# One in-order list per engine in place of slots, set-up on ScalarE, a bias in fp32r, and list places on GpSimd

## The diff under test

Each engine's steps of a pair stand in one list with the number of rounds by which each comes late; units of attention are entries like all others. Turning, copying out and the low parts are cut into one entry for each bank. The old lists had, for TensorE, (-8.25, tok_tile 0), (-7.5, 1), (-7.0, 2), (-3.0, turn_x), (-2.25, qk of the first half, both), (-1.0 and -0.5, values), (1.0 and 1.75, qk of the second half), (12.0 and 12.5, spread_rden), (14.75, project), (18.25, turn_x2), (18.75, logits), (23.0, ranks), in units after the pair's first. ScalarE's and SyncE's lists are put in the same form (not shown). The high parts of the patch, q, k and v weights are made on ScalarE, which no longer waits for GpSimd's set-up; the q, k, v weights load into other tiles, at the start. The projection's bias is a product of two fp32r rows (high and low). `places` moves from VectorE to GpSimd, with the sum over experts in three additions. In the second part the identity is kept from the first, and `got` is cleared on VectorE.

```diff
-            p_bias = sb("p_bias", [P, D])
-            one_rows = sb("one_rows", [P, T])
+            p_bias = sb("p_bias", [P, D], F32R)
+            pb_raw = sb("pb_raw", [1, D])
+            pb_hl = sb("pb_hl", [1, 2, D], F32R)
...
-            def walk(eng, body):
-
-
-                for i in range(-2, PAIRS + 3):
-                    body(i)
-
-            def keys(b, kt):
-
-                return b * N + kt * K0
+            def walk(steps):
+
+
+                first, last = min(late for late, _ in steps), max(late for late, _ in steps)
+                for i in range(first, PAIRS + last):
+                    for late, step in steps:
+                        if here(i - late):
+                            step(i - late)
...
+                sp.dma_start(qk_raw, wqk_t.rearrange("(c p) n -> p c n", p=P)).then_inc(qk_w_loaded, 16)
+                sp.dma_start(v_raw, wv_t.rearrange("(c p) n -> p c n", p=P)).then_inc(v_w_loaded, 16)
...
-                    sp.dma_start(p_bias[0:1, :], b_proj).then_inc(setup_moved, 16)
-                    sp.dma_start(one_rows[0:1, :], words(one_line[:, 0:T])).then_inc(setup_moved, 16)
+                    sp.wait_ge(dve_setup, 3)
+                    sp.dma_start(words(p_bias[0:2, :]), words(pb_hl[:])).then_inc(setup_moved, 16)
+                    sp.dma_start(words(one_rows[0:2, :]), words(one_line[:, 0:2 * T])).then_inc(setup_moved, 16)
                     sp.dma_start(p_w[:], wp_t.rearrange("(c p) n -> p c n", p=P)).then_inc(setup_moved, 16)
-                    sp.wait_ge(w_stage_free, 1)
-                    sp.dma_start(stage[:, 0:CT * D].rearrange("p (c n) -> p c n", c=CT),
-                                 wv_t.rearrange("(c p) n -> p c n", p=P)).then_inc(w_loaded, 16)
                     sp.wait_ge(pool_setup, 24)
...
+                def places(n):
+
+                    count = [n * (TILES + 9)]
+
+                    def step(ins):
+                        count[0] += 1
+                        ins.then_inc(places_own, 1)
+                        pool.wait_ge(places_own, count[0])
+
+                    pool.wait_ge(hot_made, n + 1)
+                    need(pool, listed, n * (16 * 2 * TILES))
+                    for k in range(TILES):
+                        step(pool.tensor_tensor(seen[k + 1][:T], seen[k][:T], hot_b[:T, k, :], ALU.add))
+                    pool.wait_ge(rank_read, n + 1)
+                    pool.tensor_copy(seen[0][:T], seen[TILES][:T])
+                    pool.tensor_copy(seen_b[:T], seen[TILES][:T])
+                    for j in range(2):
+                        last = pool.tensor_tensor(mine[:T, j], hot[:T, j], rank[:T], ALU.mult)
+                    step(last)
+                    step(pool.tensor_tensor(mine[:T, :, :, 0:4], mine[:T, :, :, 0:4], mine[:T, :, :, 4:8], ALU.add))
+                    step(pool.tensor_tensor(mine[:T, :, :, 0:2], mine[:T, :, :, 0:2], mine[:T, :, :, 2:4], ALU.add))
+                    step(pool.tensor_tensor(place[:T], mine[:T, :, :, 0], mine[:T, :, :, 1], ALU.add))
+                    step(pool.tensor_scalar(over[:T], place[:T], float(CAP), BIG, ALU.is_ge, ALU.mult))
+                    step(pool.tensor_tensor(place2[:T], place[:T], over[:T], ALU.add))
+
+                    pool.tensor_scalar(over[:T], valid[:T], -BIG, BIG, ALU.mult, ALU.add)
+                    for j in range(2):
+                        last = pool.tensor_scalar(start[:T, j], at_f[:T, :, j], float(SLOTS), None, ALU.mult)
+                    step(last)
+                    step(pool.tensor_tensor(place[:T], start[:T], place2[:T], ALU.add))
+                    step(pool.tensor_tensor(start[:T], place[:T], over[:T], ALU.add))
+                    pool.tensor_copy(place_i[:T], start[:T]).then_inc(place_made, 1)
+                    assert count[0] == (n + 1) * (TILES + 9)
...
-                    (23.5, lambda n: lists(n, 0)),
-                    (25.75, lambda n: lists(n, 1)),
-                    (30.75, lambda n: lists(n, 2)),
+                    (2, lambda n: places(n)),
+                    (2, lambda n: lists(n, 0)),
+                    (2, lambda n: lists(n, 1)),
+                    (2, lambda n: lists(n, 2)),
...
-                act.wait_ge(pool_setup, 24)
+                act.wait_ge(patch_w_loaded, 16 * 2)
+                act.activation(mel_wa[:MELS], stage[:MELS, :].rearrange("p (f d) -> p f d", f=TAPS),
+                               ACT.Copy).then_inc(mel_hi_made, 1)
+                act.activation(mel_wb[:MELS], stage[:MELS, :].rearrange("p (f d) -> p f d", f=TAPS),
+                               ACT.Copy).then_inc(mel_hi_made, 1)
...
+                x_hi(0, 0)
+                x_hi(0, 1)
+                act.wait_ge(qk_w_loaded, 16)
+                act.activation(qk_wh[:], qk_raw, ACT.Copy).then_inc(rest_hi, 1)
+                act.wait_ge(v_w_loaded, 16)
+                act.activation(v_wh[:], v_raw, ACT.Copy).then_inc(rest_hi, 1)
...
-                def places(n):
-
-                    step, c = chain(places_own, TILES + 5, n, 0)
-                    for k in range(TILES):
-                        step(dve.tensor_tensor(seen[k + 1][:T], seen[k][:T], hot_b[:T, k, :], ALU.add))
...
+                    (4, lambda n: residual(n)),
+                    (2, lambda n: clamp(n, 0)),
+                    (5, lambda n: weights(n)),
+                    (2, lambda n: soft(n, 0)),
+                    (4, lambda n: norm2(n)),
+                    (1, lambda n: front_a(n)),
+                    (1, lambda n: front_b(n)),
+                    (2, lambda n: clamp(n, 1)),
+                    (2, lambda n: clamp(n, 2)),
+                    (3, lambda n: divide(n)),
+                    (2, lambda n: soft(n, 1)),
+                    (1, lambda n: front_c(n)),
+                    (5, lambda n: read_ranks(n)),
+                    (2, lambda n: q_lo(n, 1)),
+                    (2, lambda n: soft(n, 2)),
+                    (2, lambda n: k_lo(n, 1)),
+                    (3, lambda n: scale_heads(n, (0,))),
+                    (2, lambda n: clamp(n, 3)),
+                    (3, lambda n: scale_heads(n, (1,))),
+                    (3, lambda n: scale_heads(n, (2,))),
+                    (1, lambda n: front_d(n)),
+                    (2, lambda n: soft(n, 3)),
+                    (2, lambda n: clamp(n, 4)),
+                    (1, lambda n: xt_lo(n, 0)),
+                    (1, lambda n: xt_lo(n, 1)),
+                    (2, lambda n: soft(n, 4)),
+                    (0, lambda n: n and x_lo(n, 0)),
+                    (2, lambda n: clamp(n, 5)),
+                    (3, lambda n: scale_heads(n, (3,))),
+                    (1, lambda n: q_lo(n, 0)),
+                    (2, lambda n: clamp(n, 6)),
+                    (2, lambda n: soft(n, 5)),
+                    (1, lambda n: k_lo(n, 0)),
+                    (2, lambda n: soft(n, 6)),
+                    (4, lambda n: top_two(n)),
+                    (0, lambda n: n and x_lo(n, 1)),
+                    (2, lambda n: clamp(n, 7)),
+                    (2, lambda n: soft(n, 7)),
...
+                constants()
+                dve.wait_ge(w_loaded, 16 * 4)
+                walk(steps)
+                dve.wait_ge(w_hi, 1)
+                dve.tensor_tensor(w1l0, w1, words(w1h0), ALU.subtract).then_inc(w_lo, 1)
...
-                    (-8.25, lambda n: tok_tile(n, 0)),
-                    (-7.5, lambda n: tok_tile(n, 1)),
-                    (-7.0, lambda n: tok_tile(n, 2)),
-                    (-3.0, lambda n: turn_x(n)),
-                    (-2.25, lambda n: qk(n, 0, 0)),
-                    (-2.25, lambda n: qk(n, 0, 1)),
-                    (-1.0, lambda n: values(n, 0, 0)),
-                    (-1.0, lambda n: values(n, 0, 1)),
-                    (-0.5, lambda n: values(n, 1, 0)),
-                    (-0.5, lambda n: values(n, 1, 1)),
-                    (1.0, lambda n: qk(n, 1, 0)),
-                    (1.75, lambda n: qk(n, 1, 1)),
-                    (12.0, lambda n: spread_rden(n, (0,))),
-                    (12.0, lambda n: spread_rden(n, (1,))),
-                    (12.5, lambda n: spread_rden(n, (2,))),
-                    (12.5, lambda n: spread_rden(n, (3,))),
-                    (14.75, lambda n: project(n, 0)),
-                    (14.75, lambda n: project(n, 1)),
-                    (14.75, lambda n: project(n, 2)),
-                    (18.25, lambda n: turn_x2(n)),
-                    (18.75, lambda n: logits(n)),
-                    (23.0, lambda n: ranks(n)),
+                    (4, lambda n: weigh(n, 6, v[n % 2])),
+                    (4, lambda n: weigh(n, 7, v[n % 2])),
+                    (3, lambda n: scores(n, 1)),
+                    (3, lambda n: values(n, 0, 0)),
+                    (3, lambda n: scores(n, 2)),
+                    (3, lambda n: values(n, 0, 1)),
+                    (3, lambda n: values(n, 1, 0)),
+                    (3, lambda n: values(n, 1, 1)),
```

(167 more changed lines are left out.)

234 lines of the change are left out of this document (62 added, 172 removed).

## What the kernel has to compute

```python
h = layernorm(patches(x) @ W + b) * gamma + beta        # 8 taps of 80 mels
a = layernorm(h); q, k, v = split(a @ w_qkv.T)
p = softplus(q @ k.T * 0.25) ** 2 * causal              # per head
h = h + (p / (p.sum(-1) + 1e-9)) @ v @ w_proj.T + b_proj
t = layernorm(h)
w = softmax(t @ W_router.T + b_router); top 2 of 8, at most CAP tokens in each expert's list, in token order
h = h + sum over the token's experts: w_e * relu(t @ w_in[e]) @ w_out[e]
```

## Where the time went without the edit

| of the profiled execution | value |
|---|---|
| time of the execution, us | 1274.57 |
| span in the profile, us | 1272.8 |
| TensorE busy, us (share) | 1105.5 (87%) |
| VectorE busy, us (share) | 773.6 (61%) |
| ScalarE busy, us (share) | 594.7 (47%) |
| GpSimd busy, us (share) | 339.7 (27%) |
| mean granted TensorE clock | 0.868 |

### Its profile

The page is one execution under the profiler, slowest core; times in us unless marked ns, Lnnn a source line. Parts: engine busy times, 40 slices in busy tenths (PEclk is TensorE's granted clock), DMA queues, the critical chain, the costliest instruction groups (busy, mean ns, idle before and its releaser), DMA issues. The chain is left out here.

```text
span 1272.8 us, 26146 instructions
## 1 busy us (share of the span) xinstructions
PE 1105.5 (87%) x10672; PEld 982.0 (77%) x10672; DVE 773.6 (61%) x2154; ACT 594.7 (47%) x1058; POOL 339.7 (27%) x256
## 2 busy tenths in 40 slices
PE   0588999999999999999999999741699999999997
PEld 0576877878878878878878777631599999999997
DVE  4467578678688688687686776542345445444541
ACT  1266656655566565565565566410224223422420
POOL 5000002202102112012021122125545545465523
PEclk9778978968888878779779889765799999999999
DMA  5311113112222221121221111031214333442422
GB/s 115 80 41 43 27 44 64 31 44 41 48 50 43 46 49 39 44 55 28 51 59 26 27 25 27 19 91 25 80 16 104 100 45 92 109 108 37 112 23 31
DMA packets 78152, 68.04 MB, mean 53 GB/s; under 512 B 34609, under 2 KB 72920, under 8 KB 77872
## 3 DMA queue, kind: packets, MB, share of 16 engines
q1 hardware_dynamic: 59024, 53.13, 15.6%
q0 software_dynamic: 17408, 12.85, 8.2%
q10 hardware_dynamic: 1600, 0.38, 0.1%
HBM read 36.93 MB, written 20.01 MB: 45 GB/s over the span
## 5 line engine op out<-in xcount | busy, mean ns | idle before, releaser
L476 POOL DMA_INDIRECT table<-entry,place_i x96 | 130.5, 1359 | 731.9 <-DVE place_i L915 479.0
L1091 PE MATMUL score<-qm,kh 32*128 32x116 f32 (+2 forms) x1536 | 157.9, 312 | 11.3 <-DVE probs_all L808 11.2
L1254 POOL DMA_INDIRECT out<-y,lists x64 | 115.7, 1808 | 143.8 <-DVE y L1336 133.2
L1293 ACT ACTIVATE hh<-inner 128x468 fp32r<-128x468 f32 x128 | 71.9, 561 | 171.6 <-PE inner L1382 171.6
L1091 PEld LDWEIGHTS score<-qm,kh 32*128 32x128 f32 (+1 forms) x1536 | 122.5, 203 | 32.9 <-issue 12.9
L1396 PE MATMUL rows<-w2l,hh 128*117 128x256 f32 x512 | 143.7, 281 | 0.0
L1327 DVE SCALAR_TENSOR_TENSOR hl<-inner,hh 128x468 fp32r<-128x468 f32 x128 | 82.6, 646 | 86.9 <-ACT hh L1293 86.9
L808 DVE SCALAR_TENSOR_TENSOR probs_all<-score,probs_all 128x744 f32<-128x744 f32 x128 | 118.6, 926 | 26.7 <-ACT probs_all L574 26.7
L569 ACT ACTIVATE probs_all<-score 128x744 f32<-128x744 f32 x128 | 100.6, 786 | 65.0 <-PE score L1096 65.0
L968 PE MATMUL work<-mel_wa,xa 120*124 120x256 f32 (+1 forms) x384 | 98.5, 294 | 31.4 <-DMA xb<-xa 31.4
L574 ACT ACTIVATE probs_all<-probs_all 128x744 f32<-128x744 f32 x128 | 105.0, 820 | 30.7 <-DVE probs_all L801 30.3
(11 more groups left out here) (176 smaller groups left out, 2746.5 us busy)
## 6 DMA issues: line engine op xcount, KB each, us to landing
probs_all<-in_w_in SPq DMA_DIRECT2D x8, 1024.0 KB, 5.3
xraw<-in_w_out SPq DMA_DIRECT2D x8, 1024.0 KB, 7.7
out<-h SPq DMA_DIRECT2D x16, 372.0 KB
tokens<-xn SPq DMA_DIRECT2D x16, 372.0 KB
xa<-xa SPq DMA_DIRECT2D x16, 310.6 KB
xb<-xa SPq DMA_DIRECT2D x16, 310.6 KB
xraw<-in_x SPq DMA_DIRECT2D x16, 233.8 KB, 4.6
xraw<-in_x SPq DMA_DIRECT2D x16, 232.5 KB, 4.8
```

What stands on the lines that cost most here:

```text
L476: pool.indirect_dma_start(out=table_dram[:, :], out_offset=bass.IndirectOffsetOnAxis(ap=place_i[:T, c, k:k + 1], axis=0), in_=entry[:T, c, ...
L1091: last = pe.matmul(o[:, :, col:col + q1 - q0], kk[r:r + 32, ct, at + key:at + key + m], qm[r:r + 32, part, :, ct, at + q0:at + q1], start= ...
L1254: pool.indirect_dma_start(out=out[:, :], out_offset=bass.IndirectOffsetOnAxis(ap=lists_sb[b][:S, s, 0:1].bitcast(U32), axis=0), in_=y[:S, ...
```

## Expected

TensorE was taken to bound the pairs, busy for 563 of 600 us. From 1279 us, less 68 (the one wait), 14 (bias) and 9 (start), came 1188 us, predicted as 1190 us, range 1135 to 1260 us.

## Measured

Change in run time: -10.3%.

The changed kernel took 1150.24 us (median of 4 runs, 1146.05 to 1152.26), beside 1281.28 us for the kernel before on the same chip; the ratio is 0.897, with a 95% interval of 0.893 to 0.902. The profiled execution has a span of 1146.6 us (before 1272.8 us) and a mean granted clock of 0.934 (before 0.868). In this document every median of a variant, and of the kernel before run beside it, leaves out the runs that fell in a slower state with a lower granted clock.

What follows compares the result with a forecast made beforehand.

Steps and rivals of the forecast that it cites:

- The term for the one wait: In each pair, TensorE's wait to turn tiles and the low clock after it: half of 9 us back, 68 us in 15 pairs.
- Places off VectorE: In the pairs, `places` leaves VectorE; named with the lists under their 68 us, with no size of its own.
- The bias in fp32r: In each pair's projection, bias matmuls at least halved: 0.9 us of 1.7 us per pair, 14 us in all.
- The start: At set-up, ScalarE no longer waits until 21.3 us; TensorE's first product, at 31.4 us, comes about 9 us earlier.
- The last pairs: In the last pair's lists, GpSimd's longer chain adds perhaps 3 us; clearing `got` elsewhere gives as much back.
- The rival: TensorE waits in two places of a pair, each dropping the clock: 1390 us at worst; chance 0.10 for slower by over 1%.

## Afterwards

### Why the prediction was right, and where its terms were off

**The outcome.** Forecast 1190 us, 1135 to 1260 us, with 0.84 for faster; measured 1150 us against 1281 us. Direction and range held. The forecast was 40 us too high, the sum of terms that missed on either side: one was 52 us too small in the loop, and a loss of 14 us at its end was put at nothing. That they partly cancel is luck.

**The main cause.** The new order of issue on all engines is the main cause. With one list of steps per engine and the new set-up alone (the steps that place tokens in the experts' lists, `places`, back on VectorE, and the projection's bias back in fp32) the kernel took 1182.5 us against 1281.5 us, so they carry 99 us of 131. Its loop of the 16 pairs was 90.7 us shorter than before, of 132.0 us with all parts. TensorE's work at full clock stayed near 38 us a pair. Before, idle time (2.9 us) and the clock at its lower level (8.3 us) made 49.1 us of it; after, 1.2 and 1.6 us make 40.7 us. Which of the changes of order does it was not taken apart: VectorE's steps between the units of attention, the turning (transposing) cut in two, and TensorE's own new order came together.

**The term for the one wait** (half of 9 us a pair, 68 us). The step that failed is the reading that "up to 9 us of each pair hang on that one wait", the wait of TensorE to turn tiles until VectorE has emptied PSUM banks. The term was to cover the lists with `places` off VectorE; together they shortened the loop by 120 us. All parts together got back 8.4 us a pair, but not through that wait. The sizes were off too: the low clock was put at 12.5 us of a pair and a loss of 6 us, while 0.84 over 48 us gives 15.4 and 7.7 us, and the trace has 16 us on average; the pair was taken from one distance of 48 us, and the average is 49.1 us. The mechanism failed in the runs. Filling the wait with idle turnings in the kernel before gave 1267.5 us against 1274.6 us; a pair became 1.3 us shorter, and new waits for VectorE took most of the 3 us that the clock gave back. Filling the next one too gave 1262.7 us against 1275.3 us though the clock rose from 0.83 to 0.93, and moving the wait by changing four slots gave 1289.6 us, with 38.7 us of new waits ahead of the scores. The kernel with slots has two limits over the same stretch of a pair: VectorE without a pause for some 18 us, and TensorE at half clock. Taking VectorE's 2.4 us of splitting the input frames out of it gave no gain (1297.3 us moved, 1278.1 us left out, against 1281.5 us); with it moved the clock stayed low for some 20 us in nearly each pair, where before it was 16 us on average. Raising the clock left VectorE's pace. None of these five edits changed the time by more than 1.8%. With the lists both are gone for the most part (the mean clock is 0.96 and the long wait is 0.8 us in 500 us), and VectorE and ScalarE have work beside the output projection (2.07 and 2.57 of 3 us, before 0.15 and 0.20). That both limits must go together is argued from these runs; slots with both lifted at once were not tried.

**Places off VectorE** had no term of its own, only a mention. It is worth 22 us: put back alone the kernel took 1172.3 us against 1150.2 us, a loop 30.7 us longer and an end 8.1 us shorter. VectorE is busy for 403 of 480 us in the changed kernel; 2.7 us more a pair brought 16.3 us of waits for emptied banks in 500 us, where there had been 4.4 us, and took the clock from 0.96 to 0.94. This is the largest term that was missing.

**The bias in fp32r** (14 us) brought 6.6 us with it alone put back (1156.8 us), and some 10 us between the two kernels with places on VectorE (1182.5 and 1172.3 us). In the loop it is 11.7 us, near the estimate; with the fp32 bias the loop also began 3.0 us sooner, for a reason that was not looked into. The estimate took the mean duration of a product, 379 ns, for its cost; products overlap, and start to start a pass at full clock is 0.21 us.

**The start** (9 us): the first product came at 22.2 us in place of 31.4 us, as forecast, and 2.3 us of it were lost again before the first product of attention weights with v, so it is worth 6.9 us. **The last pairs** (3 us for GpSimd's longer chain, given back by clearing the tile `got`, which takes the gathered tokens, elsewhere) cost 14.2 us: about 8 us are places on GpSimd, by the run that put them back. The second part's own first steps, with the clearing on VectorE, took 17.2 us in place of 14.2 us where they were to gain; no run moved the clearing back, so its share is not shown.

**The rival**, a second wait in each pair that drops the clock as the first did, did not come. A stand of 2.0 us put into each pair of the changed kernel took 1212.3 us, 3.9 us a pair, about twice the stand; the rival had charged 8.8 us for a wait of 2.8 us, about three times the wait.

On TensorE's clock, in this case's rows: after a stretch with 0.9 of 3 us busy the granted clock went to 0.50, and it came back while TensorE was busy. The Trainium skill, "TensorE: Matmul & The Clock Gate", section "What's actually happening", says that activity releases the throttle; the traces agree in that the clock rose only while TensorE was busy, but fully busy it stayed at 0.50 for 10 to 20 us in the kernel before and for some 20 us with the frame splitting moved. What ends the low stretch is left open.

### What to carry to other kernels

A wait that ends last is often a backlog of the engine it names: before pricing it, see whether that engine has a pause anywhere near, and whether it idles elsewhere in the same period. Where it does both, spread its steps over the whole period, with the engines' lists shifted against each other, rather than move the wait. Do not simply add the loss by a low clock to the wait ahead of it; here most of it hid another engine's backlog. And work that is moved to an idle engine comes back as latency where the pipeline runs empty.

### What the runs showed of the hardware that was not expected

- The granted clock can stay at 0.50 for some 20 us with TensorE busy 3.00 of each 3 us (421 to 436 us of the kernel with the frames moved).
- The first indirect DMA of the second part took 4.21 us on GpSimd while VectorE ran a memset and a subtraction of two tiles, its followers 1.07 us. The Trainium skill, "GPSIMD Engine Reference", section "Key points", says that GpSimd shares its SBUF interfaces with VectorE; the row fits this (before the change, with neither beside it, the first took 1.12 us), but no run moved the memset back, so the cause is not shown.
- GpSimd's small operations of `places` (124x3 to 124x24) take 0.19 to 0.40 us each on average, VectorE's 0.16 to 0.20 us. From the read ranks to the places it is 4.2 us with 15 operations on GpSimd (424.5 to 428.7 us) and 1.6 us with 11 on VectorE (869.8 to 871.4 us of the kernel before), so the chain is longer both by its number of operations and by the time of each.
